# Two of the last block's four layer-norm tails moved from GpSimd to VectorE

## What was changed

In the last block, g and b of tiles 1 and 3 are applied by VectorE (LN_end), with two new semaphores (scaled_end, normed_end) that count these two tiles. Tiles 0 and 2 stay with GpSimd, whose counts skip tile 1. VectorE runs LN_end of tile 1 ahead of RS of tile 3, and LN_end of tile 3 at its end. The stores wait for the semaphore that fits. The other fifteen blocks are as before.

```diff
             def store(b, t):
                 n = 4 * b + t
                 if has(b):
-                    sp.wait_ge(normed, n + 1)
+                    if b == NB - 1 and t % 2:
+                        sp.wait_ge(normed_end, (t + 1) // 2)
+                    else:
+                        sp.wait_ge(normed, n + 1 - (b == NB - 1 and t == 2))
                     sp.dma_start(out_rows[n], Y[:, n % RING, :]).then_inc(stored[n % RING], 16)
...
+            def LN_end(b, t):
+                if b != NB - 1:
+                    return
+                i = (4 * b + t) % RING
+                dve.wait_ge(centered, 4 * b + t + 1)
+                tt(Y[:, i, :], Y[:, i, :], g_row[:, :], ALU.mult).then_inc(scaled_end, 1)
+                dve.wait_ge(scaled_end, (t + 1) // 2)
+                tt(Y[:, i, :], Y[:, i, :], b_row[:, :], ALU.add).then_inc(normed_end, 1)
...
-                RC(d - 1, 1, 1), MX(d, 0), SS(d - 2, 2), RS(d - 2, 3), SS(d - 2, 3), TO(d - 1, 1, 0), AL(d - 1, 0)
+                RC(d - 1, 1, 1), MX(d, 0), SS(d - 2, 2), LN_end(d - 2, 1), RS(d - 2, 3)
+                SS(d - 2, 3), LN_end(d - 2, 3), TO(d - 1, 1, 0), AL(d - 1, 0)
...
@@ GpSimd, LN @@
                 if n == 0:
                     pool.wait_ge(rows_loaded, 64)
+                if b == NB - 1 and t % 2:
+                    return
+                done = n + 1 - (b == NB - 1 and t == 2)
                 pool.wait_ge(centered, n + 1)
                 tt(Y[:, i, :], Y[:, i, :], g_row[:, :], ALU.mult).then_inc(scaled, 1)
-                pool.wait_ge(scaled, n + 1)
+                pool.wait_ge(scaled, done)
                 tt(Y[:, i, :], Y[:, i, :], b_row[:, :], ALU.add).then_inc(normed, 1)
```

More of the change, by code:

```diff
@@ L185, in xattn_program @@
         normed = sem("normed")
+        scaled_end = sem("scaled_end")
+        normed_end = sem("normed_end")
         block = es.enter_context(nc.Block())
```

## What the kernel has to compute

```python
qh = _split_heads(q @ Wq.T + bq)          # q is x: (4, 2048, 512)
kh = _split_heads(k @ Wk.T + bk)          # k, v are the context: (4, 77, 512)
vh = _split_heads(v @ Wv.T + bv)
scores = jnp.einsum('bhqd,bhkd->bhqk', qh, kh) / scale
scores = jnp.where(mask == 0, -1000000000.0, scores)
e = jnp.exp(scores - jnp.max(scores, axis=-1, keepdims=True)) * mask
probs = e / (jnp.sum(e, axis=-1, keepdims=True) + 1e-09)
attn = jnp.einsum('bhqk,bhkd->bhqd', probs, vh)
x = attn.transpose(0, 2, 1, 3).reshape(B, S, D) @ Wo.T + bo + residual
mu = jnp.mean(x, axis=-1, keepdims=True)
var = jnp.mean((x - mu) ** 2, axis=-1, keepdims=True)
return (x - mu) / jnp.sqrt(var + 1e-05) * ln_g + ln_b
```

## Baseline

| | before |
|---|---|
| median of 3 runs | 611.68 us (610.68 to 611.72) |
| the profiled execution: its time / its span | 611.69 us / 609.9 us |
| busy TensorE (matmul) | 560.1 us, 92% of the span |
| busy VectorE | 458.3 us, 75% |
| busy ScalarE | 447.2 us, 73% |
| busy GpSimd | 460.7 us, 76% |

### Profiler output for the unedited kernel

The page is one execution under the profiler, slowest core; times in us unless marked ns, Lnnn a source line. Parts: engine busy times, 40 slices in busy tenths (PEclk is TensorE's granted clock), DMA queues, the critical chain, the costliest instruction groups (busy, mean ns, idle before and its releaser), DMA issues.

```text
span 609.9 us, 16815 instructions
## 1 busy us (share of the span) xinstructions
PE 560.1 (92%) x6528; PEld 378.3 (62%) x6528; DVE 458.3 (75%) x630; ACT 447.2 (73%) x1883; POOL 460.7 (76%) x409
## 2 busy tenths in 40 slices
PE   5794899989999999999999999999999999995891
PEld 4571576666766666666767666666666676763660
DVE  3355576949769796969787888889696969788841
ACT  3339387657867979797988979797979797978721
POOL 0305743948949897989979797989897988958877
PEclk9987799989999999999999999999999999996987
DMA  9914400212314141413224141414141412121211
GB/s 309 358 54 156 122 3 18 70 37 74 137 37 139 52 140 53 154 56 101 109 67 143 36 156 53 140 69 142 42 152 53 141 69 88 54 87 53 87 71 69
DMA packets 32788, 60.27 MB, mean 99 GB/s; under 512 B 3522, under 2 KB 4290, under 8 KB 32708
## 3 DMA queue, kind: packets, MB, share of 16 engines
q1 hardware_dynamic: 32708, 59.20, 28.8%
HBM read 42.41 MB, written 16.78 MB: 97 GB/s over the span
## 4 chain that ended last, share of the span: by engine, by line
PE 81%; ACT 8%; DVE 7%; POOL 1%; issue 1%; DMA 0%; POOLq 0%; SPq 0%; DVEq 0%
PE proj L427 29%; PE proj L290 23%; PE ring L400 6%; PE ring L377 6%; ACT E L476 6%; PE proj L424 4%; PE ring L406 3%; PE ring L363 3%; PE proj L300 2%; PE ring L372 2%; PE proj L317 2%; DVE E L554 1%; DVE rowmin L560 1%; ACT QT L468 1%; DVE AT_lo L599 1%
## 5 line engine op out<-in xcount | busy, mean ns | idle before, releaser
L476 ACT ACTIVATE E<-E,rowmin 128x77 f32<-128x77 f32 x768 | 263.8, 350 | 18.7 <-DVE rowmin L560 18.7
L699 POOL TENSOR_TENSOR E<-E,inv_sum 128x1232 f32<-128x1232 f32 x64 | 145.1, 2277 | 36.0 <-DVE inv_sum L575 36.0
L476 ACT ACTIVATION_READ_ACCUMULATOR E<-E,rowmin 128x1 f32 x768 | 146.3, 191 | 0.0
L737 POOL TENSOR_TENSOR Y<-Y,g_row 128x512 f32<-128x512 f32 x64 | 82.8, 1294 | 49.5 <-ACT Y L503 49.5
L692 POOL TENSOR_TENSOR xT_lo<-xT_in,xT_hi 128x512 fp32r<-128x512 f32 x60 | 76.1, 1290 | 44.8 <-ACT xT_hi L458 44.8
L554 DVE STREAM_TRANSPOSE E<-ring 128x1024 f32<-128x1024 f32 (+1 forms) x96 | 95.9, 1037 | 9.6 <-PE ring L377 6.2
L513 ACT ACTIVATE AT_hi<-ring 128x512 fp32r<-128x512 f32 x64 | 34.6, 594 | 80.9 <-PE ring L406 80.9
L560 DVE TENSOR_REDUCE rowmin<-E 128x32 f32<-128x2496 f32 x32 | 86.8, 2712 | 0.0
L739 POOL TENSOR_TENSOR Y<-Y,b_row 128x512 f32<-128x512 f32 x64 | 82.5, 1289 | 5.0
L587 DVE STREAM_TRANSPOSE PT_main<-E 128x1024 f32<-128x1024 f32 x64 | 78.2, 1223 | 1.2 <-POOL E L699 0.9
L608 DVE TENSOR_TENSOR Y<-proj,Y 128x512 f32<-128x512 f32 x64 | 43.4, 678 | 42.5 <-PE proj L427 42.5
(11 more groups left out here) (69 smaller groups left out, 818.7 us busy)
## 6 DMA issues: line engine op xcount, KB each, us to landing
xT_in<-in_xT SPq DMA_DIRECT2D x64, 256.0 KB, 2.8
Y<-in_x SPq DMA_DIRECT2D x64, 256.0 KB, 4.2
out_y<-Y SPq DMA_DIRECT2D x64, 256.0 KB, 2.0
PT_main<-in_maskT SPq DMA_DIRECT2D x4, 768.0 KB, 9.1
Y<-in_WqT SPq DMA_DIRECT2D x4, 256.0 KB, 5.0
WkT_in<-in_WkT SPq DMA_DIRECT2D x1, 1024.0 KB, 8.6
WvT_in<-in_WvT SPq DMA_DIRECT2D x1, 1024.0 KB, 10.4
Y<-in_WoT SPq DMA_DIRECT2D x1, 1024.0 KB, 11.4
```

Source lines behind the costliest of these rows:

```text
L476: last = cp(e, e, ACT.Exp, scale=-1.0, bias=rowmin[:, b % 2, h, r, i:i + 1], accum_out=rowsum[:, b % 2, h, r, i:i + 1])
L699: tt(e, e, inv_sum[:, b % 2, h, 2 * p:2 * p + 2, :].unsqueeze(3).broadcast_to((P, 2, HQ, SK)), ALU.mult).then_inc(probs_ready, 1)
L737: tt(Y[:, i, :], Y[:, i, :], g_row[:, :], ALU.mult).then_inc(scaled, 1)
```

## Forecast, written ahead of the run

TensorE bounds most of the span, GpSimd the end behind the last matmul. The sum -3.85 + 0.1 + 0.05 = -3.7 us takes the runs from 611.7 to 608.0 us, range 607.2 to 609.2.

## Measured

Run time stayed within half a per cent, down by 0.3%.

The changed kernel takes 609.78 us (median of 20 runs, 608.41 to 611.16) against 611.7 us before (20 runs, 610.54 to 613.3). The ratio is 0.997, with a 95% interval of 0.996 to 0.9979: 1.9 us faster, where 3.7 were forecast. The time lies above the stated range.

The account below looks back on a forecast made before the run.

Parts of the forecast that it names:

- Where the time is set: Behind the last matmul GpSimd sets the end: six passes without a stop, 599.67 to 607.40 us, 2.58 us a tile.
- Length of VectorE's passes: In the last block, each two-operand VectorE pass for tiles 1 and 3 was to take 0.69 us.
- The residual of tile 3: Tile 1's two VectorE passes, 1.43 us, fill a 1.40 us hole ahead of it, delaying it about 0.05 us.
- Tiles 2 and 3 at the end: VectorE ends near 602.7, GpSimd near 603.2; last store issued near 603.55 instead of 607.4 us: 3.85 us less.
- The stores: At the end, two stores issued 0.33 us apart; span ends 2.5 us behind the last; overlapping transfers cost 0.1 us.
- The rival: VectorE and GpSimd passes over SBUF hold each other up: 1.0 us gain left, or 611.5 us, no change (chance 0.04).

## Looking back

### Why the prediction was wrong

The prediction said 608.0 us (3.7 us faster, 607.2 to 609.2); the change measured 609.78 against 611.7 us, 1.9 us faster. The main cause of the shortfall is that a VectorE pass over two operands in SBUF and a GpSimd pass take turns and don't overlap. In the changed kernel VectorE's four new passes took 1.15 to 1.18 and 1.63 to 1.64 us instead of 0.69, and with g and b read from PSUM in place of SBUF, and the same passes on both engines, all four took 0.69 us and the tail (from the end of the last matmul to the end of the span) fell from 11.45 to 9.83 us. The copies into PSUM without the reads changed nothing (11.44 us). The forecast for the tail was 13.27 - 3.7 = 9.57 us; of the 1.88 us by which the changed kernel missed it, reading g and b from PSUM gives back 1.62.

**Where the time is set.** The prediction held that behind the last matmul GpSimd sets the end, with six passes in a row, two for each of tiles 1 to 3 (2.58 us a tile), and that the change acts on nothing else. Right: the tail was 13.27 us before and 11.45 after, a difference of 1.8 us that accounts for the measured 1.9.

**Length of VectorE's passes.** The term was 0.69 us a pass, taken from passes of the same shape at the kernel's start. Wrong here, and the step that failed: those passes ran while GpSimd was idle, and the sum took the length over to places where GpSimd is at work. With GpSimd's two passes on tile 0 cut to two columns, tile 1's passes on VectorE took 0.69 us; in the changed kernel each ended 0.54 to 0.55 us behind the GpSimd pass under way.

**The residual of tile 3.** It began 0.04 us behind the last matmul before, and the forecast added 0.05 us, as two VectorE passes for tile 1 nearly fit a hole of 1.40 us. It began 1.39 us behind, and all that follows with it. This was the larger part of the miss, 1.30 us. With tile 1 alone moved, the late residual ate the whole gain but 0.3 us (a tail of 12.99 us); with GpSimd's passes on tile 0 gone, the residual was 0.04 us late and the tail 10.14 us.

**Tiles 2 and 3 at the end.** The forecast put GpSimd's end behind VectorE's, and the last store 0.33 us behind that, 603.55 - 596.67 = 6.88 us behind the start of tile 3's residual. But tile 3's product and sum were stretched by turns with tile 2's, so VectorE ended last, 604.77 - 597.34 = 7.43 us behind it: another 0.55 us.

**The stores.** The forecast took 2.5 us from the last issue to the end and 0.1 for the overlap of two transfers. In the changed kernel the stores were not back to back, and it was 607.4 - 604.77 = 2.63 us: the last 0.03 us of the miss. Where two stores did go out behind one another (tile 3 alone moved), the stretch from GpSimd's last pass was 3.16 us, and exchanging the two stores made it 2.61. With g and b in PSUM the two also went out behind one another, and the span ended 606.7 - 603.49 = 3.21 us behind GpSimd's last pass, where the forecast had 2.95. That is the 0.26 us left between the tail of 9.83 us and the 9.57 forecast: the 0.1 us for the overlap of the transfers was too small.

**The rival.** The prediction did name this contention as the strongest way to the other side, and priced it at 1.3 us for tile 1 and up to 1.4 for tile 3. The first was right (1.30) and the second too dear (0.55), for only what remains of the other's pass is waited for, and the two engines' passes interleave. What failed is the weight: it was left out of the likeliest sum and, in the main, out of the range. And the trace of the kernel before already showed it. One form of VectorE pass over two operands in SBUF meets a GpSimd pass there, the masking of the values (L649, 128 columns). Timeline of the kernel before:

```profile
37.40 0.28 DVE L649 TENSOR_TENSOR V_tail<-V_tail,const_sb 128x128 f32<-128x128 f32 x1
...
127.56 2.28 POOL L707 TENSOR_TENSOR E<-E,rowmin 128x1232 f32<-128x1232 f32 x1
...
128.57 0.41 DVE L646 TENSOR_TENSOR V_main<-proj,bv_rows 128x256 f32<-128x256 f32 x1
128.90 1.08 DVE L649 TENSOR_TENSOR V_tail<-V_tail,const_sb 128x128 f32<-128x128 f32 x1
```

With GpSimd idle it takes 0.28 us. Under a GpSimd pass it takes 1.08 us and ends 0.14 us behind that pass (129.98 against 129.84), and so again at 168.00 us, where it takes 1.09 us. The passes with an operand in PSUM (proj) keep their length under the same GpSimd pass. The 0.69 us of the sum came from passes beside an idle GpSimd; these rows had the two lengths of one and the same pass, without and with GpSimd at work.

The Trainium skill, "SBUF — State Buffer", section "Who interferes with whom", states that VectorE and GpSimd share one pair of SBUF ports as an exclusive lock, and that "A DVE instruction with two SBUF inputs contends with a GpSimd instruction that reads SBUF", while one with at most one SBUF input, outside the modes that use both ports, does not. The traces agree on both: with two operands in SBUF a VectorE pass took 1.08 to 1.74 us when GpSimd's had come first, and with the second operand in PSUM 0.69 us. The same section says that the order of issue decides which of the two blocks the other. The traces agree: when VectorE's passes (0.66 and 0.71 us) came first, they stretched GpSimd's two-column instructions from 0.20 to 0.55 and from 0.70 to 1.14 us.

### What to carry to other kernels

Before work is moved from GpSimd to VectorE, or set beside it, ask for each pass where its operands lie: a VectorE pass with two operands in SBUF (shown here for float32 tensor_tensor) takes turns with GpSimd's passes, and what stands behind it in VectorE's order is late by most of what is left of GpSimd's pass. The trace at hand may show it: look for one form of pass with two lengths, as the 0.28 and 1.08 us above. A row vector copied into a free PSUM bank by an idle engine removes the wait (tail 11.45 to 9.83 us here), and folding the mean and the scale into such passes removes whole hops between engines (a tail of 7.47 us, and 605.04 us in all). A duration measured where the other engine is idle isn't the duration beside it.

### What the runs showed of the hardware that wasn't expected

- A VectorE pass of 512 columns that comes second ends 0.54 to 0.56 us behind GpSimd's pass, each time, so that 0.69 us of work showed as 1.08 to 1.74 us. Of 128 columns it ended 0.14 to 0.15 us behind. So the wait costs what is left of the other's pass less some 0.14 us. The other way round, a GpSimd pass of 512 columns that came second ended 1.11 to 1.13 us behind VectorE's, and took 1.59 to 1.72 us instead of 1.26.
- GpSimd's shortest instructions pay as well. Beside VectorE passes of 512 columns, one of two columns went from 0.20 to 0.55 us and another from 0.70 to 1.14 us, which together cost the tail 0.8 us (10.97 us against 10.14 with the collision at tile 0 removed).
- A last store that was issued right behind another ended the span about 0.5 us later than one issued alone (3.16 against 2.61 us behind GpSimd's last pass), some 0.4 us of it for the other store's issue.
